# A mixture-of-experts stage: the shared expert computed for 512 tokens at once, ahead of the routed blocks

## The diff under test

The shared expert is no longer cut into blocks of 128 tokens. Its width of 352 is cut into pieces of 128, 128 and 96, and for each of two halves of 512 tokens a piece is computed turned (width on the partitions, tokens along the row), so no transpose follows; all six pieces stand before the first routed block. Its weights have a layout of their own (two parts instead of two pseudo-experts). Five weight parts (two shared, three experts) instead of two are split inside the output projection. Two more raw buffers lie over the transposed input and are used once the shared products are done. The remaining splits are spread over the first 14 routed steps. A few small buffers of the routing move to PSUM.

```diff
-FRONT = 10
-ORDER = [("s", n) for n in range(FRONT)]
-for u in range((NSH - FRONT) // 2):
-    ORDER += [("r", 2 * u), ("r", 2 * u + 1), ("s", FRONT + 2 * u), ("s", FRONT + 2 * u + 1)]
+SHARED_CHUNKS = (128, 128, 96)
+NSH = 2 * len(SHARED_CHUNKS)
-POOL_LO = 6
+POOL_LO = 7
+RAW_SLOT = (0, 1, 0, 1, 0, 1, 0) + (2, 3, 1, 0) * 2 + (2, 3, 1)
+OUT_SPLIT_AT = (3, 5, 10, 12, 15)
+OUT_SPLITS = len(OUT_SPLIT_AT)
+for n in range(POOL_LO, N_W):
+    for part in range(2):
+        at = NSH + 5 * (2 * (n - POOL_LO) + part) // 8
+        ACT_HI[at - 1] = ACT_HI.get(at - 1, ()) + ((n, part),)
+        DVE_LO[at] = DVE_LO.get(at, ()) + ((n, part),)
...
 # SyncE, load(n)
+                    elif r >= 2:
+                        sp.wait_ge(sem(f"{s}_gu"), since(s, "gu") + 2 * NSH)
+                        sp.wait_ge(sem(f"{s}_logits"), since(s, "logits") + 2)
...
 # ScalarE, output projection
-                    elif h == 7:
-                        expert_hi(nxt, 0)
-                    elif h == 12:
-                        expert_hi(nxt, 1)
+                    if h in OUT_SPLIT_AT:
+                        expert_hi(nxt, OUT_SPLIT_AT.index(h))
...
 # GpSimd, feed-forward
                 norm(s, 0)
-                w_lo(0)
-                w_lo(1)
-                pool.wait_ge(sem(f"{s}_w_lo"), since(s, "w_lo") + 4)
+                for n in range(OUT_SPLITS):
+                    w_lo(n)
+                pool.wait_ge(sem(f"{s}_w_lo"), since(s, "w_lo") + 2 * OUT_SPLITS)
                 norm(s, 1)
...
 # VectorE, feed-forward
                 starts()
                 places()
-                step(4)
                 hot(0)
-                step(5)
                 hot(1)
-                step(6)
+                shared_mul(3)
+                shared_lo(3)
+                shared_mul(4)
+                shared_lo(4)
                 tables()
                 experts()
-                step(7)
+                shared_mul(5)
+                shared_lo(5)
                 shifted()
+                shared_add(0)
+                shared_add(1)
+                x_lo(0)
+                x_lo(1)
+                mul(NSH)
...
 # TensorE, feed-forward
+                def shared_gate_up(k):
...
+                    def product(bank, first):
+                        return three(ps[0:rows, bank, :], lambda e, a: w_sh[:, a, 2 * I_S * e + first + P * c:2 * I_S * e + first + P * c + rows],
+                                     lambda e, b: xt(b, e, HALF * half, HALF))
...
+                def shared_down(k):
...
+                    for m in range(4):
+                        o = ps[:, ACC[before][half] + m // 2, D * (m % 2):D * (m % 2) + D]
+                        for n, (a, w) in enumerate(((0, 0), (0, 1), (1, 0))):
+                            ins = t_.matmul(o, (sh_hi, sh_lo)[a][s][0:rows, k % 2, P * m:P * m + P],
+                                            w_sh[0:rows, w, SH_DOWN + D * c:SH_DOWN + D * c + D],
...
-                gate_up(0)
-                for j in range(NM):
-                    if j == 2:
-                        norm(s, 1, ACC[before][1])
-                    elif j == 3:
-                        logits(s, 1)
-                    elif j == 4:
-                        ranks()
-                    elif j == 7:
-                        table(0)
-                        table(1)
+                shared_gate_up(0)
+                shared_gate_up(1)
+                norm(s, 1, ACC[before][1])
+                shared_down(0)
+                shared_gate_up(2)
+                logits(s, 1)
+                shared_down(1)
+                ranks()
+                shared_gate_up(3)
+                shared_down(2)
+                shared_gate_up(4)
+                table(0)
+                table(1)
+                shared_down(3)
+                shared_gate_up(5)
+                shared_down(4)
+                shared_down(5)
+                find_expert(NSH)
+                find_expert(NSH + 1)
+                turn_x(0)
+                turn_x(1)
+                gate_up(NSH)
+                for j in range(NSH, NM):
```

More of the change, by code:

```diff
@@ L92, in build @@
         z = sb("z", [P, NT, D])
+        over = ExitStack()
+        with over:
+            raw_x = sb("raw_x", [P, 2, NC * TP], c=over)
         xt_hi = sb("xt_hi", [P, NC, TP], F32R)
@@ L162, in build @@
             with over:
-                w_sh = sb("w_sh", [P, N_SH, SLOT], F32R, over)
+                w_sh = sb("w_sh", [P, 2, SHW], F32R, over)
+            sh_sg, sh_h, sh_hi, sh_lo = {}, {}, {}, {}
+            for s in "fg":
+                over = ExitStack()
+                with over:
+                    sb(f"sh_hole_{s}", [P, SH_SLOTS[s][0] * SLOT], c=over)
+                    sh_sg[s] = sb(f"sh_sg_{s}", [P, 2, HALF], c=over)
+                    sh_h[s] = sb(f"sh_h_{s}", [P, 2, HALF], c=over)
+                    sh_hi[s] = sb(f"sh_hi_{s}", [P, 2, HALF], F32R, over)
+                    sh_lo[s] = sb(f"sh_lo_{s}", [P, 2, HALF], F32R, over)
             over = ExitStack()
@@ L374, in ffn @@
                 sp.dma_start(ie[:, :], d["ie"]).then_inc(sem(f"{s}_consts"), 16)
-                load(1)
+                for n in range(1, OUT_SPLITS):
+                    load(n)
                 sp.wait_ge(sem(f"{before}_oacc"), 2 * HA)
@@ L378, in ffn @@
                 sp.dma_start(cb[:, :], d["cb"]).then_inc(sem(f"{s}_kc"), 16)
-                for n in range(2, N_W):
+                for n in range(OUT_SPLITS, N_W):
                     load(n)
@@ L803, in h_lo @@
                                     ALU.subtract).then_inc(sem(f"{s}_h_lo"), 1)
[L805 to L809, removed]
                 def step(j):
-                    if j + 2 < NM and ORDER[j + 2][0] == "r":
-                        x_lo(ORDER[j + 2][1])
+                    if j + 2 < NM:
+                        x_lo(j + 2 - NSH)
                     if j + 1 < NM:
@@ L1357, in y_out @@
                     s_.copy(yb[:, u, :], ps[:, ACC[before][0] + b % 2, 0:D]).then_inc(sem(f"{s}_ye"), 1)
-                silu(0)
-                for j in range(NM):
-                    if j + 2 < NM and ORDER[j + 2][0] == "r":
-                        x_hi(ORDER[j + 2][1])
+                shared_silu(0)
+                shared_hi(0)
+                shared_silu(1)
+                norm(s, 1, ACC[before][1])
+                keep_z(s, 1)
+                shared_hi(1)
+                expert_hi(s, 5)
+                shared_silu(2)
+                shared_hi(2)
+                shared_silu(3)
+                expert_hi(s, 6)
+                shared_hi(3)
+                shared_silu(4)
+                shared_hi(4)
+                shared_silu(5)
+                shared_hi(5)
+                x_hi(0)
+                x_hi(1)
+                silu(NSH)
+                for n, part in ACT_HI.get(NSH - 1, ()):
+                    expert_hi(s, n, part)
+                for j in range(NSH, NM):
+                    if j + 2 < NM:
+                        x_hi(j + 2 - NSH)
                     if j + 1 < NM:
@@ L1693, in ranks @@
                 def ranks():
+                    pe.wait_ge(sem(f"{s}_kc"), since(s, "kc") + 32)
                     pe.wait_ge(sem(f"{s}_chosen"), since(s, "chosen") + 2)
@@ L1748, in turn_x @@
                     pe.wait_ge(sem(f"{s}_gat{u}"), since(s, f"gat{u}") + 16 * (b // XG_RING + 1))
+                    if b == 1:
+                        pe.wait_ge(sem(f"{s}_shx"), since(s, "shx") + 4)
                     if b >= 2:
```

274 lines of the change are left out of this document (164 added, 110 removed).

## The program it belongs to

```python
def _mlp(x, wg, wu, wd):
    return silu(x @ wg.T) * (x @ wu.T) @ wd.T

scores = softmax(x @ gate_w.T)                  # 16 experts
topk_w, topk_idx = top_k(scores, 4)             # 4 of them for each token
topk_w = topk_w / sum(topk_w)
cw = zeros((T, E)).at[arange(T)[:, None], topk_idx].add(topk_w)
for e in range(16):                             # width I = 176
    y += cw[:, e, None] * _mlp(x, w_gate[e], w_up[e], w_down[e])
return y + _mlp(x, sw_gate, sw_up, sw_down)     # shared expert, width 352
```

## The kernel as it stood

| | |
|---|---|
| median of 3 runs | 1451.98 us (1450.86 to 1457.43) |
| the profiled execution, time and span | 1450.68 us, 1448.8 us |
| TensorE matmul busy | 1301.5 us, 90% of the span |
| VectorE busy | 1045.6 us, 72% |
| ScalarE busy | 857.6 us, 59% |
| GpSimd busy | 844.2 us, 58% |
| mean granted TensorE clock | 0.962 |
| chain that ended last | TensorE 43%, issue 18%, GpSimd 16%, VectorE 12%, DMA 5% (the load of raw expert weights 3%), ScalarE 3% |

### One profiled run, no edit

The page is one execution under the profiler, slowest core; times in us unless marked ns, Lnnn a source line. Parts: engine busy times, 40 slices in busy tenths (PEclk is TensorE's granted clock), DMA queues, the critical chain, the costliest instruction groups (busy, mean ns, idle before and its releaser), DMA issues.

```text
span 1448.8 us, 28609 instructions
## 1 busy us (share of the span) xinstructions
PE 1301.5 (90%) x8118; PEld 1091.1 (75%) x8118; DVE 1045.6 (72%) x2575; ACT 857.6 (59%) x2125; POOL 844.2 (58%) x748
## 2 busy tenths in 40 slices
PE   5999999999979995979999999899999998989992
PEld 3888888897968884667777777677777778878882
DVE  5666666655767655758888888688888886677655
ACT  1444444455436653358887777687878885426652
POOL 3545555540245774357878787687878650345773
PEclk9999999999979998989999999999999999979996
DMA  3000000001336436112222222222222202236435
GB/s 119 27 27 27 27 26 26 17 1 47 109 97 196 144 103 236 34 45 55 59 56 59 56 60 56 51 54 63 56 61 51 59 1 71 101 103 206 128 104 189
DMA packets 51007, 108.88 MB, mean 75 GB/s; under 512 B 11248, under 2 KB 21040, under 8 KB 50608
## 3 DMA queue, kind: packets, MB, share of 16 engines
q1 hardware_dynamic: 39728, 80.39, 19.2%
q0 software_dynamic: 9024, 24.65, 5.5%
q10 hardware_dynamic: 2112, 2.10, 0.4%
HBM read 64.37 MB, written 15.47 MB: 55 GB/s over the span
## 4 chain that ended last, share of the span: by engine, by line
PE 43%; issue 18%; POOL 16%; DVE 12%; DMA 5%; ACT 3%; SPq 1%; POOLq 0%; DVEq 0%; ACTq 0%
PE ps L1516 29%; PE ps L1671 7%; POOL pb_odd L1143 4%; POOL yt L1143 3%; DMA raw_w<-in_wx 3%; PE ps L1910 2%; DVE rb L546 2%; POOL z L1143 2%; PE ps L1785 2%; POOL rb L1128 2%; POOL pb_low L1143 2%; PE ps L1603 1%; DVE pt_lo L930 1%; PE ps L1752 1%; DVE x_res L871 1%
## 5 line engine op out<-in xcount | busy, mean ns | idle before, releaser
L930 DVE TENSOR_TENSOR pt_lo<-ps,pt_hi 128x512 fp32r<-128x512 f32 (+3 forms) x384 | 205.3, 548 | 53.8 <-ACT pt_hi L1434 46.9
L915 DVE TENSOR_REDUCE nmb<-ps 128x1 f32<-128x1024 f32 (+7 forms) x256 | 191.9, 750 | 29.8 <-PE ps L1516 28.6
L1434 ACT CAST pt_hi<-ps 128x512 fp32r<-128x512 f32 (+3 forms) x384 | 178.9, 481 | 57.1 <-PE ps L1910 49.1
L1516 PE MATMUL ps<-kh,qh 128*128 128x512 f32 (+3 forms) x768 | 199.5, 368 | 5.6 <-issue 3.0
L1516 PE MATMUL ps<-pt_hi,vst 128*128 128x512 f32 (+3 forms) x384 | 156.2, 407 | 1.3 <-DVE ra L895 1.3
L1516 PEld LDWEIGHTS ps<-kh,qh 128*128 128x128 f32 x768 | 129.2, 191 | 28.5 <-ACT yt L1424 5.1
L1080 POOL DMA_INDIRECT z<-zbuf,gidx x94 | 96.2, 1024 | 73.9 <-DVE sidx L761 30.3
L1222 ACT ACTIVATE pa<-sma,nmax 128x192 f32<-128x192 f32 x128 | 57.3, 449 | 129.4 <-DVE nmax L583 105.2
L1516 PE MATMUL ps<-pt_lo,vst 128*128 128x512 f32 (+3 forms) x384 | 132.4, 348 | 0.0
L1045 POOL TENSOR_TENSOR pa<-pa,rinv 128x384 f32<-128x384 f32 x64 | 53.0, 828 | 130.4 <-DVE rinv L591 130.4
L1143 POOL TENSOR_TENSOR pb_odd<-pb_odd,rib 128x1024 f32<-128x1024 f32 (+1 forms) x64 | 105.4, 1672 | 24.0 <-DVE rib L922 23.4
(11 more groups left out here) (240 smaller groups left out, 4167.9 us busy)
## 6 DMA issues: line engine op xcount, KB each, us to landing
raw_w<-in_wx SPq DMA_DIRECT2D x36, 608.0 KB, 3.9
rb<-raw SPq DMA_DIRECT2D x176, 64.0 KB, 2.0
yg<-ybuf SPq DMA_DIRECT2D x8, 1024.0 KB, 9.0
qh<-qt_hi SPq DMA_DIRECT2D x60, 128.0 KB, 2.3
qh<-qt_lo SPq DMA_DIRECT2D x60, 128.0 KB, 2.3
wa<-in_wa SPq DMA_DIRECT2D x16, 384.0 KB, 3.0
wb<-in_wb SPq DMA_DIRECT2D x8, 384.0 KB, 3.2
wo_a<-in_wo_a SPq DMA_DIRECT2D x16, 128.0 KB, 2.0
```

Of the source, the lines that this page charges most:

```text
L915: v.tensor_reduce(nmb[:, par, i:i + 1], ps[:, b:b + 2, :].rearrange("p b k -> p (b k)")[:, 0:P * (t + 1)], AX.X, ALU.max, negate=True).the ...
L930: v.tensor_tensor(pt_lo[:, s % 3, at], ps[:, 4 + s % 2, at], pt_hi[:, s % 3, at].bitcast(F32), ALU.subtract).then_inc(sem("b_pt_lo"), 1)
L1434: s_.copy(pt_hi[:, s % 3, at], ps[:, 4 + s % 2, at]).then_inc(sem("b_pt_hi"), 1)
L1516: return t_.matmul(o, l, r, start=start, stop=stop)
```

## On the chip

The edit saved 0.76% of the run time.

| | before | after |
|---|---|---|
| median, 6 runs each | 1453.95 us (1450.86 to 1458.13) | 1443.86 us (1439.95 to 1446.62) |
| the profiled execution's span | 1448.8 us | 1441.9 us |
| TensorE matmul busy | 1301.5 us | 1301.8 us |
| mean granted TensorE clock | 0.962 | 0.963 |

The ratio of the times is 0.9924 (95% interval 0.9904 to 0.9944): faster by 0.8%, about 11 us. The forecast was 24 us.

A forecast was written before the change was run, and what follows sets the result against it. It took GpSimd's gather and scatter issues, roughly 2.5 us a routed block, as the bound, with VectorE near that pace early. 9 us of waits plus 3 us of earlier start a stage, 24 for two: 1452 - 24 = 1428 us, range 1412 to 1447.

The forecast's parts named there:

- the main mechanism: Both feed-forward stages: six wide shared pieces and five expert splits run ahead, removing interleaving, so waits for late blocks shrink.
- 9 us of waits: First gather to last scatter: of 14 us of waiting a stage, 4 to 6 remain; the sum counts 9 us saved.
- the earlier start: Start of the gathers in each feed-forward stage: 3 us a stage in the sum, from an expected 2 to 4.
- What sets the stage: Routed blocks: GpSimd's 47 gathers and 47 scatters need roughly 2.5 us a block, TensorE 2.24 us once weights are there.
- The pace of the first steps: First 14 routed steps: 22 half splits make VectorE the limit at 2.75 us a block, near GpSimd's own pace.
- The size of the waits: First gather to last scatter: 134 us, about 120 filled by 94 issues, the other 14 us waits for late blocks.
- What caused the waits: Routed blocks came late because expert weights were missing and because six shared blocks were still interleaved; 14 us of waits.
- The first gather: Routing: table products (5.85 us) stand earlier in TensorE's order and bring the gathers forward by 2 to 4 us.
- the added splits on GpSimd: Output projection: three extra splits cost mostly idle GpSimd some 10 us and just end before the second variance arrives.
- The way to lose: Late splits or tile loads delay routing while loads crowd gathers: 10 us a stage over the gain, about 1460 us.
- late splits: Output projection: splits, or tile loads behind them, arrive late and hold up the second normalization and so all routing.
- four loads at once: Feed-forward stages: four loads at once crowd the gathers; with late splits, 10 us a stage more than the gain.

## Review

### Why the forecast was half right

The change made the kernel faster by about 11 us (1453.95 to 1443.86 us, ratio 0.9924, interval 0.9904 to 0.9944), where 24 us were forecast. The main cause of the gain is that GpSimd, which issues 47 gathers and 47 scatters in each feed-forward stage, waits less for routed blocks whose expert weights come late: 4.5 and 5.2 us instead of 10.8 and 10.9, because the weights come earlier, through four raw buffers and five early splits; the share of the splits was not tested by itself. With two raw buffers in the otherwise unchanged new kernel the waits were 19.8 and 18.5 us and the kernel took 1468.07 us, slower than before the change.

The direction and the main mechanism were right, and three terms of the sum were wrong: it took 9 us of waits off each stage, and the stretch from first gather to last scatter shortened by 6.7; it took 3 us for the earlier start, and that gave 0.8; and it had nothing for attention B, which took 6 us longer.

- **What sets the stage.** The forecast said that from the first gather to the last scatter GpSimd's issues of about 1.3 us are the floor. Right, but the floor is shallow: with 11 of the 47 gathers left out (14 us of issues) the stretch shortened by only 3.8 and 6.1 us after the change, since GpSimd then waited 13 us for routed blocks. The pace of the first steps, forecast at 2.75 us a block for VectorE's splits, came out close: the first twelve blocks behind the first scatter passed at 2.70 us each (446.64 to 478.99 us).
- **The size of the waits.** The forecast took the 134 us of the stretch less 120 us of issues, found 14 us of waits and expected 9 of them to go and 4 to 6 to remain. This is the term of the sum that was mis-sized most in the stage. Summed gap by gap, the waits were 10.8 us, because 94 issues (95.9 and 94.5 us) with 93 gaps of 0.30 us make 124 and 122 us and not 120 (its own rows give 1.02 + 1.00 + 0.6 = 2.63 us a block, where it took 2.5); 4.5 and 5.2 us remained, as forecast, so that 6.3 and 5.7 us went. In the eight stages of four profiles whose new stages are left as they are the stretch is 126.4 to 129.7 us, against 133.6 to 139.4 in six old ones. This term was too large by 2 to 3 us a stage.
- **What caused the waits.** The forecast blamed the missing weights and the shared blocks between the routed ones alike. The second was wrong: with all 16 shared blocks ahead of the routed ones in the old kernel the time did not fall (ratio 1.0019, interval 0.9999 to 1.0039) and GpSimd waited 14.1 and 11.4 us. So the blocks between the routed ones did not cause the waits; they filled them.
- **The first gather.** The forecast had it 2 to 4 us earlier, because the table products stand earlier in TensorE's order. It came 1.3 us later in the first stage and 1.6 us earlier in the second, counted from the stage's first variance; 0.8 us earlier by the means of eight new and six old stages. From the second variance on the forecast was right, 31.9 us instead of 34.5. But the second variance itself came 1.8 us later behind the first (27.1 against 25.3 us). 1.5 us of that are the change's, as old and new stages at the same granted clock show (24.8 and 26.3 us at 1.00, 26.3 and 27.8 at 0.94); the rest is chance, as 2 of those six old stages and 4 of the eight new ones held a short time at 1.2 GHz. The forecast had said that the added splits on GpSimd end in time and lie where that engine is idle; but VectorE stood still beside them, so that four normalizing instructions took 3.60 us instead of 1.38. With the splits held back 1.0 us of the 1.5 came back at the same clock. A second loss stands behind the second variance: the router's logits for the second half had moved behind a third shared product on TensorE, so that VectorE idled 5.08 us for them; with the logits moved ahead of it the first gather came 1.5 us earlier than in those eight stages, and the kernel took 1435.10 us. The idle time of the engine that gets the work says nothing about a port, or an order, that another engine needs.
- **Attention B.** The sum had nothing for it, as its code is unchanged, and it took 6 us longer: 674.1 us in the mean of eight new kernels against 668.2 in three old ones (8.0 us between the two profiled executions of before and after). The cause is the length of TensorE's program ahead of it: 95 tiny matmuls added there in idle time brought it to 669.8 us, 97 of them in the old kernel brought that one from 667.6 to 674.0 us, and a shift of SyncE's program alone did nothing (674.9 us), each in one profiled execution. So about 6 of the 13 us missing from the forecast are no property of the new stage. How the program's length costs them is open; TensorE's instruction fetches fall together with every long issue of SyncE there, which explains a part at most.
- **The way to lose.** The forecast feared that late splits hold up the second normalization, and that four loads at once crowd the gathers. The first happened, by way of VectorE and at 1.5 us a stage, where both together were to cost ten. The second did not matter: with the free buffers refilled first the early gathers landed in 3.9 us at most instead of 6.1, and the ratio stayed the same (0.9930 against 0.9924).

The sum as it should have been: 6.7 us of stretch a stage (128.4 us in the mean of eight unchanged new stages, 135.2 in six old ones), 0.8 us a stage for the earlier gather (59.0 against 59.8 us in the same stages), 15 us for two, less 6 us in attention B, gives 9 us; 10 to 11 were measured.

With the splits held back, the logits ahead and the tables ahead, and TensorE's, ScalarE's and VectorE's programs filled up to about their old length, the kernel took 1435.66 us (ratio 0.9880, interval 0.9855 to 0.9907), about 6 us below the changed kernel by the ratios, though the intervals touch (0.9904 is the lower end of the change's); the logits moved alone gave 1435.10 us (0.9843 to 0.9910), and that the other edits add to it is not shown in the whole time.

### What to carry to other kernels

Before filler work is taken out from between two stages, ask what it filled: here the interleaved blocks covered waits for weights, and their removal, with two buffers, made the kernel slower; with four it pays. Work that is put on an engine because it idles must also be checked against the engine that shares something with it, and against the chain whose order it displaces; both show in the trace as one instruction grown several times over, or as one idle gap ahead of a single small row. When a stage that the change leaves alone moves by several us in every variant of a kernel and in none of the old one, pad the program to its old length before looking for a reason in the data. And before two stages are compared, look at the clock granted in each: a single execution of the same code differed here by 1.5 us in 25.

### What the hardware showed that was not expected

- Beside a two-operand instruction of GpSimd on SBUF several VectorE instructions lasted until it ended: 0.69 us became 2.96 beside one of 2.54 us, and an operation on 32 columns, 0.18 us before the change, took 2.27 us beside the split of the seventh weight part. The old kernel had such places too (2.34 us instead of 0.69 at 376.19 us), only not ahead of the normalization.
- The same stretch of code, from first to second variance, took one of two lengths in each kernel, 1.5 us apart: 24.8 us at a mean granted clock of 1.00 and 26.3 at 0.94 in the old kernels, 26.3 and 27.8 in the new.
- Code that is identical ran 6 us (0.9%) longer or shorter with the number of instructions ahead of it on TensorE: 667.6, 670.8 and 674.0 us in the old kernel with 0, 32 and 97 tiny matmuls added in an idle stretch.
- In attention B an issue of a move on SyncE took 1.0 to 1.9 us instead of 0.60 only while a 16 KB packet of TensorE's instruction queue was under way: 90 of 90 such issues in sixteen profiled kernels, against 158 of 5,158 shorter ones.
